# A four-layer graph network on one core: small record work taken out of the node pass into stages of its own

## The edit

The errands of `nodes` are removed. The scatter of the records by destination goes to GpSimd in `small_weights`; `records` then loads them, turns the columns on TensorE so that rows of 128 consecutive edges are written and read back, and flags run boundaries; `counts` makes the counts and coefficients; both stand ahead of `nodes`. The scatter by source stays in `nodes`, now one DMA a step in steps 0 to 39, and `records_by_src` behind `nodes` does the rest of that work; its running count is drawn into columns by 40 matmuls in place of a trip through DRAM. `m.recs[0]` moves from `m.big` to `m.h[0]`. The four-byte column transfers (`allow_slow_non_contiguous`) are gone. `gat` and what follows it are as before.

```diff
@@ -516,14 +516,19 @@
     meane, meana, psW = m.PS[0:ED, 0:1], m.PS[:, 8:8 + H], m.PS[:, 512:512 + 4 * D]
     loaded, summed, mean, drawn, dve_own = (
         sem("sw_loaded"), sem("sw_summed"), sem("sw_mean"), sem("sw_drawn"), sem("sw_dve"))
-    raws, flipped, cleared, blocks, stored = (
-        sem(f"sw_{k}", 0) for k in ("raws", "flipped", "cleared", "blocks", "stored"))
+    moved, raws, flipped, cleared, blocks, stored = (
+        sem(f"sw_{k}", 0) for k in ("moved", "raws", "flipped", "cleared", "blocks", "stored"))
 
     nc.all_engine_barrier()
     with nc.Block() as block:
         @block.gpsimd
         def _(pool):
             pool.memset(bd, 0.0).then_inc(cleared, 1)
+            for k in range(ET):
+                pool.indirect_dma_start(
+                    m.rec_d[:, :], bass.IndirectOffsetOnAxis(ap=m.ranks[0][:, k:k + 1], axis=0),
+                    m.recs[0][:, RW * k:RW * k + RW], None).then_inc(moved, 16)
+            pool.wait_ge(moved, ET * 16)
 
...
+def records(nc, sem, m):
...
+        @block.sync
+        def _(sp):
+            sp.dma_start(srec3, m.rec_d.rearrange("(t q) c -> q t c", q=P)).then_inc(loaded, 16)
+            sp.wait_ge(filled, 3 + ONE)
+            sp.dma_start(m.row_d[0:1, 0:1], ends[0:1, 0:1]).then_inc(wrote, 16)
+            sp.dma_start(m.row_d[0:1, EP + 1:EP + 2], ends[0:1, 1:2]).then_inc(wrote, 16)
+            sp.dma_start(m.row_d[2:3, EP:EP + 1], ends[0:1, 2:3]).then_inc(wrote, 16)
+            sp.wait_ge(rowed, 1 + ONE)
+            sp.dma_start(m.row_d[0, 1:EP + 1].rearrange("(t q) -> t q", q=P), row[0:ET, 0:P])\
+                .then_inc(wrote, 16)
+            sp.dma_start(m.row_d[1, 0:EP].rearrange("(t q) -> t q", q=P), row[0:ET, P:2 * P])\
+                .then_inc(wrote, 16)
+            sp.wait_ge(wrote, 80 + ONE)
+            sp.dma_start(prev[0:ET, :], m.row_d[0, 0:EP].rearrange("(t q) -> t q", q=P))\
+                .then_inc(back, 16)
+            sp.dma_start(nxt[0:ET, :], m.row_d[0, 2:EP + 2].rearrange("(t q) -> t q", q=P))\
+                .then_inc(back, 16)
+            sp.wait_ge(flags, 1 + ONE)
+            sp.dma_start(m.row_d[2, 0:EP].rearrange("(t q) -> t q", q=P), keep[0:ET, :])\
+                .then_inc(kept, 16)
+            sp.wait_ge(kept, 16 + ONE)
+
+        @block.gpsimd
+        def _(pool):
+            pool.memset(ends[:, 0:2], -5.0).then_inc(filled, 1)
+            pool.memset(ends[:, 2:4], 0.0).then_inc(filled, 1)
+            pool.iota(m.place[:, :], pattern=[[P, ET]], base=0, channel_multiplier=1).then_inc(filled, 1)
+
+        @block.vector
+        def _(dve):
+            link = Link(dve, dve_own)
+            dve.wait_ge(loaded, 16 + ONE)
+            dve.memset(m.dstc[:, 0:1], -5.0)
+            dve.tensor_copy(m.dstc[:, 1:ET + 1], srec3[:, :, 1])
+            dve.tensor_copy(m.relc[:, :], srec3[:, :, 2]).then_inc(cols, 1)
+            dve.wait_ge(back, 32 + ONE)
+            dve.tensor_tensor(keep[0:ET, :], row[0:ET, 0:P], prev[0:ET, :], ALU.is_equal)
+            dve.tensor_tensor(last[0:ET, :], row[0:ET, 0:P], nxt[0:ET, :], ALU.not_equal)\
+                .then_inc(flags, 1)
+            dve.wait_ge(flipped, 1 + ONE)
+
+            link(dve.tensor_copy(lastc, psL))
+            link(dve.tensor_scalar(far, lastc, -float(FAR), float(FAR), ALU.mult, ALU.add))
+            link(dve.tensor_tensor(lastc, lastc, m.dstc[:, 1:ET + 1], ALU.mult))
+            link(dve.tensor_tensor(lastc, lastc, far, ALU.add))
+            dve.tensor_copy(m.posidx[:, :], lastc)
+
+        @block.scalar
+        def _(act):
+            act.wait_ge(turned, 1 + ONE)
+            act.activation(row[0:ET, :], psA, ACT.Copy).then_inc(rowed, 1)
+
+        @block.tensor
+        def _(pe):
+            pe.wait_ge(cols, 1 + ONE)
+            pe.transpose(psA[:, 0:P], m.dstc[:, 1:ET + 1], m.ident[:, :])
+            pe.transpose(psA[:, P:2 * P], m.relc[:, :], m.ident[:, :]).then_inc(turned, 1)
+            pe.wait_ge(flags, 1 + ONE)
+            pe.transpose(psL, last[0:ET, :], m.ident[0:ET, 0:ET]).then_inc(flipped, 1)
...
+def counts(nc, sem, m):
...
+        @block.gpsimd
+        def _(pool):
+
+            pool.memset(sL[0:32, :], 0.0).then_inc(cleared, 1)
+            pool.memset(sA[0:32, :], 0.0).then_inc(cleared, 1)
+
+        @block.sync
+        def _(sp):
+            sp.dma_start(m.big[0:R, 3 * EP:4 * EP + 1],
+                         m.row_d[2, 0:EP + 1].partition_broadcast(R)).then_inc(keeps, 16)
+            sp.wait_ge(cleared, 1 + ONE)
+            sp.dma_start(sL[0:R, :], m.row_d[1, 0:EP].partition_broadcast(R)).then_inc(rel_in, 16)
+            sp.wait_ge(rel_in, 16 + ONE)
+            sp.wait_ge(keeps, 16 + ONE)
+
+        @block.vector
+        def _(dve):
+            link = Link(dve, dve_own)
+            link(dve.tensor_scalar(valid, m.place[:, :], float(E), None, ALU.is_lt))
+            link(dve.tensor_tensor(by8(oh), m.iota[:, 0:R].unsqueeze(1).to_broadcast([P, ET, R]),
+                                   bc(m.relc[:, :], R), ALU.is_equal))
+            link(dve.tensor_tensor(by8(oh), by8(oh), bc(valid, R), ALU.mult))
+            dve.wait_ge(rel_in, 16 + ONE)
+            dve.wait_ge(cleared, 2 + ONE)
+            link(dve.tensor_scalar(sA[0:R, :], sL[0:R, :], m.part[0:R, :], None, ALU.is_equal))
+            dve.wait_ge(keeps, 16 + ONE)
+            link(dve.tensor_tensor_scan(sF[0:R, :], sK[0:R, :], sA[0:R, :], 0.0, ALU.mult, ALU.add))
+            link(dve.tensor_tensor_scan(sA[0:R, ::-1], keep_next[:, ::-1], sF[0:R, ::-1], 0.0,
+                                        ALU.mult, ALU.max))
+            to_edge_major(dve, link, sA, sF, cnt)
+            link(dve.tensor_tensor(tmp, oh, cnt, ALU.mult))
+            link(dve.tensor_reduce(sel, by8(tmp), AX_X, ALU.add))
+            link(dve.tensor_scalar(sel, sel, 1.0, None, ALU.max))
+            link(dve.reciprocal(sel, sel))
+
+            old3 = m.srec[:, :].rearrange("p (t c) -> p t c", c=RW)
+            norm = m.srec[:, :].bitcast(F32).rearrange("p (t c) -> p t c", c=RW)[:, :, 3]
+            dve.tensor_tensor(by8(m.coef[0][:, :]), by8(oh), bc(norm, R), ALU.mult)
+            for l in range(2):
+                to4 = m.coef[1 + l][:, :].rearrange("p (t b) -> p t b", b=NB)
+                comp = m.comps_b[:, l * R * NB:(l + 1) * R * NB].rearrange("p (r b) -> p b r", b=NB)
+                for b in range(NB):
+                    link(dve.tensor_tensor(by8(mixes), by8(oh),
+                                           comp[:, b, :].unsqueeze(1).to_broadcast([P, ET, R]),
+                                           ALU.mult))
+                    link(dve.tensor_reduce(to4[:, :, b], by8(mixes), AX_X, ALU.add))
+                dve.tensor_tensor(to4, to4, bc(sel, NB), ALU.mult)
+            dve.tensor_copy(spot, old3[:, :, 5])
+            link(dve.tensor_copy(valid, old3[:, :, 0]))
+            link(dve.tensor_scalar(far, spot, float(EP), None, ALU.is_lt))
+            for v, base in ((0, N), (1, N + EP)):
+                link(dve.scalar_tensor_tensor(mixes[:, 0:ET], spot, float(base), valid, ALU.add,
+                                              ALU.subtract))
+                link(dve.tensor_tensor(mixes[:, 0:ET], mixes[:, 0:ET], far, ALU.mult))
+                link(dve.tensor_tensor(m.idx[v][:, :], mixes[:, 0:ET], valid, ALU.add))
...
+def records_by_src(nc, sem, m):
...
+        @block.sync
+        def _(sp):
+            sp.dma_start(srec3, m.rec2_d.rearrange("(t q) c -> q t c", q=P)).then_inc(loaded, 16)
+            sp.wait_ge(cleared, 1)
+            sp.dma_start(m.row2_d[0:1, 0:1], ends[0:1, 0:1]).then_inc(wrote, 16)
+            sp.dma_start(m.row2_d[0:1, EP + 1:EP + 2], ends[0:1, 1:2]).then_inc(wrote, 16)
+            sp.wait_ge(rowed, 1)
+            sp.dma_start(m.row2_d[0, 1:EP + 1].rearrange("(t q) -> t q", q=P), row[0:ET, :])\
+                .then_inc(wrote, 16)
+            sp.wait_ge(wrote, 48)
+            sp.dma_start(prev[0:ET, :], m.row2_d[0, 0:EP].rearrange("(t q) -> t q", q=P))\
+                .then_inc(back, 16)
+            sp.dma_start(nxt[0:ET, :], m.row2_d[0, 2:EP + 2].rearrange("(t q) -> t q", q=P))\
+                .then_inc(back, 16)
+            sp.wait_ge(flags, 1)
+            sp.dma_start(m.row2_d[1, 0:EP].rearrange("(t q) -> t q", q=P), keep[0:ET, :])\
+                .then_inc(kept, 16)
+            sp.wait_ge(kept, 16)
+            sp.dma_start(kp, m.row2_d[1:2, 0:EP]).then_inc(kp_in, 16)
+            sp.wait_ge(kp_in, 16)
+
+        @block.vector
+        def _(dve):
+            link = Link(dve, dve_own)
+            dve.wait_ge(loaded, 16)
+            dve.memset(m.srcc[:, 0:1], -5.0)
+            dve.tensor_copy(m.srcc[:, 1:ET + 1], srec3[:, :, 0]).then_inc(cols, 1)
+            dve.wait_ge(back, 32)
+            dve.tensor_tensor(keep[0:ET, :], row[0:ET, :], prev[0:ET, :], ALU.is_equal)
+            dve.tensor_tensor(last[0:ET, :], row[0:ET, :], nxt[0:ET, :], ALU.not_equal)\
+                .then_inc(flags, 1)
```

(143 more changed lines are left out.)

## What the kernel has to compute

```python
edge_index = jnp.stack([src, dst])
h = relu(_layernorm(x));  x = x + _L0(h, ...)   # GAT: softmax per dst of a_src[src]+a_dst[dst]+a_edge
h = relu(_layernorm(x));  x = x + _L1(h, ...)   # seg = edge_rel*N + edge_dst, weighted by edge_norm
h = relu(_layernorm(x));  x = x + _L2(...)      # two RGCN layers:
    cnt = segment_sum(ones, seg); inv_cnt = 1 / maximum(cnt, 1)          # per (relation, dst)
    agg = segment_sum(x[src], seg) * inv_cnt
    out = einsum('rni,rio->no', agg, einsum('rb,bio->rio', comp, basis)) + x @ root + bias
h = relu(_layernorm(x));  x = x + _L3(...)      # x@W1.T + b1 + (mean over out-edges of x[dst])@W2.T + b2
```

## Baseline

| quantity | value |
|---|---|
| measured, median of three | 2330.6 us |
| the profiled execution | 2341.32 us, span 2339.6 us |
| busy share PE / DVE / ACT / POOL | 73% / 63% / 33% / 35% |
| small_weights: POOL's memset starts, VectorE's last copy starts | 190.56, 213.25 us |
| nodes: first load of x, next stage's first DMA | 215.45, 1119.02 us |
| 236 to 466 us: PE busy of 230, granted clock | 191.15 us, 0.95 |
| 466 to 780 us: PE busy of 314, granted clock | 237.15 us, 0.89 |
| 780 to 836 us: PE busy of 56, granted clock | 54.01 us, 1.00 |
| VectorE's wait for the run boundaries by destination, at 555.26 us | 30.41 us |
| POOL idle between its first and second addition of a step, at 799.09 us | 1.80 us |

### One profiled run, no edit

One profiled execution on the slowest core, in us unless ns is written; L12 is line 12 of the kernel. 1 busy time (PEld: TensorE's weight loads), 2 busy tenths in 40 slices (PEclk: granted clock), 3 DMA queues, 4 the chain that ended last, 5 costly groups with the idle time before them and its releaser, 6 DMA issues. The chain is left out here.

```text
span 2339.6 us, 24656 instructions
## 1 busy us (share of the span) xinstructions
PE 1713.0 (73%) x7424; PEld 1183.1 (51%) x7424; DVE 1469.7 (63%) x3860; ACT 767.6 (33%) x1349; POOL 825.0 (35%) x632
## 2 busy tenths in 40 slices
PE   3662689874878999899255459999699969994333
PEld 2452566653656777677133245665355535553223
DVE  4894677764888877775388847564266627874222
ACT  0011556643545766565022134443111101111000
POOL 0001555542544333332755251200631042322776
PEclk9995899997989999999555579999899979997667
DMA  4003334478723489442444131111421121111322
GB/s 116 0 0 95 131 143 160 155 88 111 155 108 143 169 145 185 147 160 117 124 138 138 60 117 63 63 37 37 131 76 54 45 81 53 61 50 41 127 88 76
DMA packets 145696, 233.36 MB, mean 100 GB/s; under 512 B 77451, under 2 KB 103060, under 8 KB 139669
## 3 DMA queue, kind: packets, MB, share of 16 engines
q1 hardware_dynamic: 123180, 175.48, 26.6%
q0 software_dynamic: 22400, 56.46, 8.3%
HBM read 92.23 MB, written 142.04 MB: 100 GB/s over the span
## 5 line engine op out<-in xcount | busy, mean ns | idle before, releaser
L1930 PE MATMUL PS<-xs,big 128*128 128x512 f32 x640 | 286.0, 601 | 0.0
L888 POOL TENSOR_TENSOR xs<-xs,bias_b 128x1024 f32<-128x1024 f32 (+1 forms) x40 | 92.7, 2317 | 441.3 <-ACT xs L451 441.3
L1047 PE MATMUL PS<-w,hT 128*128 128x272 f32 x632 | 170.0, 415 | 47.2 <-DVEq L928 34.8
L496 PE MATMUL PS<-hT,wr 128*128 128x512 f32 (+1 forms) x400 | 189.5, 619 | 18.7 <-ACT hT L982 16.5
L1930 PEld LDWEIGHTS PS<-xs,big 128*128 128x128 f32 x640 | 120.9, 194 | 138.1 <-issue 138.1
L469 PE MATMUL PS<-ident,big 128*128 128x128 f32 x400 | 65.8, 319 | 162.3 <-DMA big<-H_d,srec 114.3
L487 PE MATMUL PS<-wr,h 128*128 128x256 f32 x628 | 145.6, 385 | 22.3 <-ACT h L1003 22.1
L1047 PEld LDWEIGHTS PS<-w,hT 128*128 128x128 f32 x632 | 124.0, 202 | 73.2 <-DVEq L928 36.0
L1059 PE MATMUL PS<-w1t,h 128*128 128x256 f32 x628 | 157.9, 398 | 0.6 <-ACT h L982 0.6
L469 PEld LDWEIGHTS PS<-ident,big 128*128 128x128 f32 x400 | 55.3, 165 | 177.5 <-DMA big<-H_d,srec 118.3
L487 PEld LDWEIGHTS PS<-wr,h 128*128 128x128 f32 x628 | 116.6, 191 | 45.1 <-issue 30.8
(11 more groups left out here) (265 smaller groups left out, 3624.2 us busy)
## 6 DMA issues: line engine op xcount, KB each, us to landing
xt_d<-xh SPq DMA_DIRECT2D x39, 1056.0 KB
xs<-in_x SPq DMA_DIRECT2D x39, 512.0 KB, 4.3
hn_d<-xh SPq DMA_DIRECT2D x39, 512.0 KB, 2.6
yn_d<-xh SPq DMA_DIRECT2D x39, 512.0 KB, 3.0
out<-xs SPq DMA_DIRECT2D x39, 512.0 KB, 2.9
hn_d<-big SPq DMA_DIRECT2D x10, 512.0 KB, 4.8
hn_d<-h SPq DMA_DIRECT2D x10, 512.0 KB, 3.8
rt_d<-big SPq DMA_DIRECT2D x10, 512.0 KB, 2.7
```

What stands on the lines that cost most here:

```text
L496: last = pe.matmul(ps[:, f * 512:f * 512 + n * P], w[:, c * D + f * P:c * D + (f + 1) * P], hT[:, c * 512:c * 512 + n * P], start=(c == 0) ...
L888: pool.tensor_tensor(out, x, row.unsqueeze(1).to_broadcast([P, n, D]), ALU.add)\
L1047: last = pe.matmul(ps[:, i * 512:i * 512 + WX], hT0[:, c * 512 + t * P:c * 512 + (t + 1) * P], m.w0[:, c * WX:(c + 1) * WX], start=(c == 0 ...
L1930: last = pe.matmul(ps[:, z * 512:(z + 1) * 512], rT[g % 2][:, c * 512 + t * P:c * 512 + (t + 1) * P], wb[:, c * NB * D + z * 512:c * NB * ...
```

## Expected

The node pass, with TensorE nearly full, was taken to bound this part of the kernel. Work added in the open, 154 us, less 128 us removed from the pass, gave plus 26 us: 2357 us, range 2336 to 2380.

## Measured

Run time went up by 0.64%.

The changed kernel takes 2347.6 us (median of five, 2345.24 to 2349.87) against 2332.9 us of the kernel before on the same chip (five, 2328.48 to 2336.82): a ratio of 1.0064, 95% interval 1.0047 to 1.0082. It is slower by 14.8 us.

A forecast was written before the change was run, and what follows sets the result against it.

The forecast's parts named there:

- The node pass is bound by TensorE, and errands cost by what they disturb: Node pass: undisturbed step 18.58 us, TensorE nearly full; errands cost about 133 us over 38 steps, 128 us of it gained.
- the one DMA a step that stays: Node pass, GpSimd: one indirect DMA a step, about 1.3 us, almost fits 1.80 us of idle time; 5 us left for it.
- Two ways in which errands disturb: Node pass: four indirect DMAs a step delay GpSimd's second addition; VectorE's scans and four-byte transfer waits (one 30.41 us) stop the pipeline.
- The scatter in small_weights, plus 32 us: small_weights: 40 indirect DMAs take some 51 us alone, the last lands 3.3 us later; end near 246 us instead of 214.
- Records, 20 us: Records stage, ahead of the node pass: a 6.4 us load, three more trips of about 3 us, turns and barriers; 20 us.
- Counts, 60 us: Counts stage: VectorE 48 us, including two 10.8 us scans and 10 us for coefficients; with memset, broadcasts and barrier 60 us.
- The stage by source, 42 us: Behind the node pass: repeated trips, a 10.8 us scan and 40 small matmuls at an estimated 8 us; 42 us.

## Review

### Why the prediction was right, and which terms missed

The forecast was that the kernel gets slower, since the record work taken out costs more in the open than it cost inside the node pass: 2357 us, 26 us more. It got slower, by 14.8 us, to 2347.6 us, inside the range of 2336 to 2380. The mechanism was right. The size was not: the profiles of the two kernels differ by 7.8 us, less than a third of the 26, and that the medians come nearer to the forecast is luck.

**The main cause** is an exchange with two nearly equal sides. Small work of 146.0 us now stands where nothing covers it (34.1 us more in small_weights for the scatter by destination, 12.9 us in records, 56.5 us in counts, 42.5 us behind the pass), and the node pass got only 139.5 us shorter in the same two profiles (136.4 us in its 38 full steps, 3.1 us in filling and draining). With 1.2 us more behind them, that is the 7.8 us by which the profiles differ. The other 7 us of the measured 14.8 lie in how the profiled executions stand to the timed ones, and no stage could be named for them. By halves: the half by destination (its scatter, records and counts), built alone, adds 103.5 us and gives back 92.6, and that kernel is slower by a ratio of 1.0063 (1.0034 to 1.0091), about the whole change's 1.0064. The half by source adds 42.5 us and gives back the other 43.8 us: neutral, but only as the sum of two opposite moves. Its scatter, one DMA a step in place of clumps of four, is worth 27.9 us; its other errands cost the pass 13 to 16 us, and 42.5 us in the open. With only those errands taken out of the kernel before, and the clumps left, it took 2365.7 us, slower by a ratio of 1.0144. With the half by source back inside the changed kernel and its scatter two a step, it took 2332.4 us, level with the kernel before.

**The node pass is bound by TensorE, and errands cost by what they disturb.** Right. Forecast was that a step without them takes 18.58 us and that the pass gives back 128 us; the steps took 18.5 us and the pass gave back 139.5 us in the profile. Where the term was too small: 5 us were set aside for the one DMA a step that stays, and it cost nothing. GpSimd still waited 1.26 us behind it. The rest is 3.1 us of filling and draining, which the sum didn't have, and two first steps shorter than 18.5 us (16.8 and 17.7). The forecast named delays and stops of the pipeline as the whole of the gain. Of the 136.4 us, 102.4 were time in which TensorE stood, and 34.0 go with its clock: the same 3262 matmuls kept it busy for 703.3 us at a granted clock of 0.94 and for 669.3 us at 0.99.

**Two ways in which errands disturb: clumps on GpSimd, and four-byte transfers with VectorE's waits.** Both are real. Clumps: 27.9 us for ten, measured by putting the same 40 DMAs of the changed kernel into clumps of four. Four-byte transfers: with runs of 160 bytes in their place, in the kernel before, the pass took 31.5 us less. They were not the larger part even where they stood, in steps 12 to 17, which lost 54 us: 22.8 us of it went with the wide runs. Of the rest, some 16 us are the clumps of the scatter by source, which fall into the same steps, and as much are VectorE's waits for a load and a read back that it reached before they were issued (9.4 and 6.5 us, left with wide runs). The two scans of 10.8 us stand in steps 18 and 19, which took 29.2 and 29.9 us in place of 18.5; clumps stand there too.

**The scatter in small_weights, plus 32 us.** Measured 34.1 us: 50.9 us of GpSimd, one DMA after another, beside some 23 us of other work that was there before (190.56 to 213.9 us).

**Records, 20 us.** Measured 12.9 us. The term that missed is the price of a round trip: 3 us were taken each, and the gaps between the issues of one and the next (255.91 to 257.32, 257.63 to 259.73, 259.73 to 262.50 us) are 1.4 to 2.8 us. The load took 4.6 us, not the 6.4 us that it took inside the busy pass.

**Counts, 60 us.** Measured 56.5 us, VectorE busy for 50.3 of them, as its rows of before said.

**The stage by source, 42 us.** Measured 42.5 us, but by luck, since two misses cancel: beside the scan and the matmuls the sum left some 23 us for its trips, which took 12.9 us up to the scan, and the 40 small matmuls that draw the count into columns took 17.2 us where 8 us were estimated. The granted clock was 0.50 in this stage, the lower of its two levels, and TensorE does little else there: 80 instructions of 215 ns each from start to start, for one column each.

Summed, the added work was forecast at 154 us and came to 146.0; the removed at 128 and came to 139.5 in the profile. Both misses point to a smaller loss, and together they are 19.5 us, most of the 26 forecast. The medians differ by 14.8 us and the profiles by 7.8, because the profiled execution of the kernel before lay 8.5 us above its median and that of the changed kernel 1.5 us above its own.

### What to carry to other kernels

Price work hidden in a pipeline by what the pipeline gets back without it, step by step, not by its busy time: here the same 40 indirect DMAs cost nothing at one a step, 16.4 us at two and 27.9 us at four. Of what was changed here only the spreading of the scatter paid. That suggests thinning small work out and mending its transfers where it stands before moving it out of a full pipeline; a kernel with both scatters spread and all transfers wide inside the pass was not run, so what that would give isn't measured. A stage of its own costs every round trip and every scan in full, so what stands behind its scatter for 13 to 16 us inside should stay inside when it costs 42.5 us outside.

### What the runs showed that was not expected

The kernels with the destination errands inside the pass seem to scatter more from run to run: the kernel before from 2320.45 to 2336.17 us over thirteen runs, the one with wide runs from 2296 to 2313 us over four, and the one with only the source half taken out from 2358 to 2368 us over four; the changed kernel stayed within 4.6 us in five runs, and the kernel before, timed beside it, within 8.3 us in five. What sets an execution of such a kernel apart wasn't followed.

A DMA of 5120 pieces of 4 bytes holds those behind it at their issue: the next store of 512 KB took 18.6 us to issue, and 0.4 us when the pieces were 160 bytes.
